# Wider moving columns, dummy f32r matmuls and new step orders in a two-layer transformer kernel

**Profile.** One profiled execution on the slowest core, in us unless ns is written; L12 is line 12 of the kernel. 1 busy time (PEld: TensorE's weight loads), 2 busy tenths in 40 slices (PEclk: granted clock), 3 DMA queues, 4 the chain that ended last, 5 costly groups with the idle time before them and its releaser, 6 DMA issues.

```text
span 3184.9 us, 49468 instructions
## 1 busy us (share of the span) xinstructions
PE 2869.9 (90%) x19424; PEld 2386.1 (75%) x19424; DVE 2181.7 (69%) x5558; ACT 1451.4 (46%) x2369; POOL 487.5 (15%) x246
## 2 busy tenths in 40 slices
PE   5899899998998989999999999989999898999967
PEld 4677778777777877778777787877788777777855
DVE  5367777567777677677676776677666677777665
ACT  3445454354444355454444544455444454444322
POOL 1111111011111011111011111011110111111000
PEclk8899999899999999999997999999899999999978
DMA  2000000000000000000000000000000000000000
GB/s 100 4 1 3 6 3 6 1 3 6 3 6 3 3 4 3 6 3 6 1 3 6 3 6 3 1 6 3 6 2 6 1 3 6 3 6 1 1 4 4
DMA packets 19400, 19.20 MB, mean 6 GB/s; under 512 B 1121, under 2 KB 17889, under 8 KB 19041
## 3 DMA queue, kind: packets, MB, share of 16 engines
q1 hardware_dynamic: 19168, 16.03, 1.5%
HBM read 11.84 MB, written 4.19 MB: 5 GB/s over the span
## 4 chain that ended last, share of the span: by engine, by line
PE 66%; DVE 23%; POOL 5%; issue 3%; ACT 3%; DMA 0%; SPq 0%; POOLq 0%; DVEq 0%; ACTq 0%
PE PS L504 21%; PE PS L584 14%; PE PS L749 10%; PE PS L570 7%; POOL rn L476 3%; DVE ss L954 3%; PE PS L556 3%; POOL prs L481 2%; PE PS L668 2%; PE PS L604 2%; PE PS L646 2%; DVE arena L960 2%; DVE xn L994 2%; PE PS L655 1%; DVE stats L921 1%
## 5 line engine op out<-in xcount | busy, mean ns | idle before, releaser
L901 ACT ACTIVATE arena<-PS 128x512 f32<-128x512 f32 x400 | 238.5, 596 | 726.9 <-PE PS L504 725.3
L584 PEld LDWEIGHTS PS<-vx,pT 128*128 128x128 f32 x4096 | 511.3, 199 | 43.8 <-issue 25.7
L584 PE MATMUL PS<-vx,pT 128*128 128x65 f32 x4096 | 513.9, 281 | 5.4 <-DVE arena L976 3.3
L749 PE MATMUL PS<-WF,arena 128*128 128x128 f32 x3200 | 412.1, 278 | 3.3 <-DVE xr L1195 1.7
L749 PEld LDWEIGHTS PS<-WF,arena 128*128 128x128 f32 x3200 | 386.8, 192 | 34.6 <-issue 24.1
L504 PE MATMUL PS<-xTh,WH 128*128 128x512 f32 x864 | 384.9, 446 | 23.3 <-DVE arena L1174 21.5
L476 POOL TENSOR_TENSOR rn<-ss,half_neg 128x16 f32<-128x16 f32 x128 | 372.5, 2932 | 177.6 <-DVE ss L955 177.6
L1174 DVE SCALAR_TENSOR_TENSOR arena<-arena,PS 128x512 f32<-128x512 f32 x400 | 274.0, 685 | 179.6 <-ACT arena L901 176.4
L811 ACT ACTIVATE pT<-PS 128x1024 f32<-128x1024 f32 x256 | 257.8, 1019 | 256.7 <-PE PS L570 256.7
L481 POOL TENSOR_TENSOR prs<-parg,half_neg 128x8 f32<-128x8 f32 (+1 forms) x64 | 74.5, 1164 | 1862.3 <-DVE parg L1060 860.6
L504 PE MATMUL PS<-xTl,WH 128*128 128x512 f32 x864 | 348.5, 403 | 0.0
(11 more groups left out here) (146 smaller groups left out, 4457.8 us busy)
## 6 DMA issues: line engine op xcount, KB each, us to landing
xin<-in_x SPq DMA_DIRECT2D x32, 128.0 KB, 2.1
out_x<-xr SPq DMA_DIRECT2D x16, 256.0 KB, 2.3
arena<-in_wr SPq DMA_DIRECT2D x7, 512.0 KB, 6.1
WF<-in_wf SPq DMA_DIRECT2D x1, 2240.0 KB, 14.4
arena<-in_wr SPq DMA_DIRECT2D x2, 578.0 KB, 7.2
arena<-in_wr SPq DMA_DIRECT2D x1, 196.0 KB, 7.6
arena<-in_wr SPq DMA_DIRECT2D x1, 144.0 KB, 6.0
VEC<-in_vec SPq DMA_DIRECT2D x1, 128.0 KB, 3.4
```

The source lines that it names most:

```text
L584: last = pe.matmul(bank(A_OUT)[:, c0:c0 + DH + 1], pT[:, g % 3, e, kc, qc * P:qc * P + P], vx[:, kc, 2 * j + e, :], start=(kc == 0), stop= ...
L749: last = pe.matmul(bank(B_ONE)[:, t * P:t * P + P], hid[:, s % 4, t * P:t * P + P], WF[:, m.down_col(s):m.down_col(s) + D], start=(j == 0) ...
L901: act.activation(th[:, s % 2, :], bank(B_TWO), ACT.Tanh, scale=0.5).then_inc(m.th_ready.sem, 1)
```

**Starting point.**

| what | value |
|---|---|
| time, median of 3 runs | 3196.86 us (3184.62 to 3212.89) |
| profiled execution: time, span | 3186.73 us, 3184.9 us |
| mean granted TensorE clock | 0.954 of full speed |
| TensorE matmul busy | 2869.9 us (90%) |
| TensorE weight load busy | 2386.1 us (75%) |
| VectorE busy | 2181.7 us (69%) |
| ScalarE busy | 1451.4 us (46%) |
| GpSimd busy | 487.5 us (15%) |
| chain that ended last | TensorE 66%, VectorE 23%, GpSimd 5%, issue 3%, ScalarE 3% |

**Computes.**

```python
x = x + attn0(layernorm(x))        # q, k normalised per head; softmax(50*tanh(q.k/50)/8) @ v @ Wo
x = x + ffn0(layernorm(x))         # 4-head attention, then shared + top-2 of 8 experts (SwiGLU)
x = x + attn1(layernorm(x))        # theta = 0.5 + 0.2*sigmoid(qk) + 0.15*tanh(qk) + 0.1*relu(qk); softmax(theta) @ v
x = x + ffn1(layernorm(x))         # logits = flat @ Wr.T; top 2 of 8 experts, val * silu(gate) @ W2
```

**Modification.** The values' matmuls of the large attention move 128 columns in place of 65, each into its own 128-column part of the bank (the columns past 65 are the next head's values and aren't read). The routers' matmuls move 128 columns in place of 8. A new step, `warm`, issues two f32r matmuls of 512 columns into a bank that is not in use at that moment; it waits for nothing and nothing reads its result. 22 such steps a unit stand in TensorE's list. The three lists of steps are otherwise put into a new order; the work in a step is the same (shown: all of TensorE's list and one stretch of VectorE's).

```diff
 PE_ORDER = """
-    a_qk:0,0,0 a_qk:0,0,1 f_turn_x a_qk:0,1,0 a_qk:0,1,1 f_project f_scores:0 f_scores:1 a_v:0 f_turn:0 f_turn:1
-    f_scores:2 a_v:1 a_pairs:0,0,0 f_scores:3 f_values:0 a_pairs:0,0,1 f_turn:2 f_turn:3 a_pairs:0,1,0
-    f_values:1 a_pairs:0,1,1 f_out a_scores:0 a_scores:1 m_turn_x:0 a_scores:2 a_values:0 a_scores:3 m_router:0
-    m_up:0,0 a_values:1 m_up:0,1 a_scores:4 a_values:2 a_scores:5 m_down:0,0 a_values:3 m_up:0,2 m_down:0,1
-    a_scores:6 m_up:0,3 m_down:0,2 m_up:0,4 a_values:4 m_down:0,3 m_up:0,5 a_scores:7 m_down:0,4 a_values:5
-    m_up:0,6 a_values:6 m_down:0,5 m_up:0,7 m_down:0,6 m_up:0,8 a_values:7 m_down:0,7 a_turn:1 a_turn_out:0
-    a_turn_out:1 m_down:0,8 a_out:0 a_qk:1,0,0 l_turn_x a_qk:1,0,1 a_qk:1,1,0 l_project a_qk:1,1,1 l_scores:0
-    l_scores:1 a_v:2 a_v:3 a_pairs:1,0,0 l_turn:0 a_pairs:1,0,1 l_values:0 l_turn:1 a_pairs:1,1,0 l_values:1
-    a_pairs:1,1,1 l_out a_scores:8 a_scores:9 a_scores:10 m_turn_x:1 a_values:8 a_scores:11 m_router:1 m_up:1,0
-    a_values:9 m_up:1,1 a_scores:12 m_up:1,2 a_values:10 m_down:1,0 m_up:1,3 a_scores:13 m_up:1,4 a_values:11
-    m_up:1,5 m_down:1,1 m_up:1,6 a_scores:14 m_up:1,7 a_values:12 m_down:1,2 m_up:1,8 a_scores:15 a_values:13
-    m_up:1,9 m_down:1,3 m_up:1,10 a_values:14 m_up:1,11 m_down:1,4 m_up:1,12 m_down:1,5 m_up:1,13 a_values:15
-    m_up:1,14 m_down:1,6 a_turn:0+ a_turn_out:2 a_turn_out:3 m_up:1,15 a_out:1 m_down:1,7
+    a_qk:0,0,0 a_qk:0,0,1 f_turn_x a_qk:0,1,0 f_project a_qk:0,1,1 f_scores:0 f_scores:1 warm:0,0 warm:0,3 a_v:0
+    warm:0,1 f_turn:0 f_turn:1 a_v:1 f_scores:2 warm:0,4 f_scores:3 f_values:0 a_pairs:0,0,0 f_turn:2 f_turn:3
+    a_pairs:0,0,1 f_values:1 a_pairs:0,1,0 warm:3,0 warm:3,2 f_out a_pairs:0,1,1 warm:3,3 warm:3,4 warm:3,1
+    a_scores:0 a_scores:1 a_scores:2 m_turn_x:0 warm:3,6 a_values:0 m_router:0 a_scores:3 m_up:0,0 a_values:1
+    a_scores:4 a_values:2 m_up:0,1 a_scores:5 m_down:0,0 m_up:0,2 a_values:3 a_scores:6 m_down:0,1 m_up:0,3
+    m_down:0,2 a_values:4 m_up:0,4 a_scores:7 m_down:0,3 m_up:0,5 a_values:5 m_down:0,4 m_up:0,6 a_values:6
+    m_down:0,5 m_up:0,7 m_down:0,6 m_up:0,8 a_values:7 m_down:0,7 a_turn:1 a_turn_out:0 a_turn_out:1 m_down:0,8
+    a_out:0 a_qk:1,0,0 l_turn_x a_qk:1,0,1 warm:1,1 a_qk:1,1,0 l_project a_qk:1,1,1 l_scores:0 l_scores:1
+    warm:1,7 a_v:2 warm:1,2 a_v:3 warm:1,4 warm:1,6 warm:1,5 a_pairs:1,0,0 warm:1,3 l_turn:0 warm:1,0
+    a_pairs:1,0,1 l_values:0 l_turn:1 a_pairs:1,1,0 l_values:1 l_out a_pairs:1,1,1 warm:2,2 warm:2,1 warm:2,3
+    a_scores:8 a_scores:9 warm:2,0 a_scores:10 m_turn_x:1 a_values:8 a_scores:11 m_router:1 a_values:9 m_up:1,0
+    a_scores:12 m_up:1,1 a_values:10 m_up:1,2 m_down:1,0 m_up:1,3 a_scores:13 m_up:1,4 a_values:11 m_up:1,5
+    m_down:1,1 m_up:1,6 a_scores:14 a_values:12 m_up:1,7 m_down:1,2 m_up:1,8 a_scores:15 a_values:13 m_up:1,9
+    m_down:1,3 m_up:1,10 a_values:14 m_up:1,11 m_down:1,4 m_up:1,12 m_down:1,5 m_up:1,13 a_values:15 m_up:1,14
+    a_turn:0+ a_turn_out:2 a_turn_out:3 m_down:1,6 m_up:1,15 a_out:1 m_down:1,7
 """
...
-    a_pairs:0,1,0 f_values:1 a_pairs:0,1,1 f_out f_norm f_centre m_turn_x:0 a_values:0 m_router:0 m_top_a:0
-    a_norm:1 m_up:0,0 m_top_b:0 a_values:1 a_centre:1 a_values:2 m_top_c:0 m_up:0,1 m_down:0,0 a_values:3
...
+    f_values:1 a_pairs:0,1,0 f_out a_pairs:0,1,1 f_norm f_centre a_norm:1 m_turn_x:0 a_values:0 m_router:0
+    m_top_a:0 m_top_b:0 m_up:0,0 a_values:1 a_values:2 m_top_c:0 m_up:0,1 m_down:0,0 m_up:0,2 m_down:0,1
...
...
         kT = arena[:, 6144:8192].rearrange("p (j n) -> p j n", j=HP)
         pT = sb("pT", [P, 3, 2, 2, SEQ])
         sq = pT[:, 0:2, :, :, :].rearrange("p a b c d -> p a (b c d)")
-        vx = sb("vx", [P, 2, H, DH + 1])
+        V_COLS = 2 * H * (DH + 1)
+        vx_flat = sb("vx", [P, V_COLS + P - (DH + 1)])
+        vx = vx_flat[:, 0:V_COLS].rearrange("p (t h d) -> p t h d", t=2, h=H)
         xin = sb("xin", [P, T, D])
         xn_a = sb("xn_a", [P, 2, D])
         xTh_a = sb("xTh_a", [P, SEQ], F32R)
...
                     pe.wait_ge(o_normed.sem, o_normed.at(i, g))
                 for qc in range(2):
                     for e in range(2):
-                        c0 = (qc * 2 + e) * (DH + 1)
+                        c0 = (qc * 2 + e) * P
                         for kc in range(2):
-                            last = pe.matmul(bank(A_OUT)[:, c0:c0 + DH + 1], pT[:, g % 3, e, kc, qc * P:qc * P + P],
-                                             vx[:, kc, 2 * j + e, :], start=(kc == 0), stop=(kc == 1))
+                            v0 = (kc * H + 2 * j + e) * (DH + 1)
+                            last = pe.matmul(bank(A_OUT)[:, c0:c0 + P], pT[:, g % 3, e, kc, qc * P:qc * P + P],
+                                             vx_flat[:, v0:v0 + P], start=(kc == 0), stop=(kc == 1))
                 last.then_inc(o_psum.sem, 1)
             def a_turn_out(i, t):
...
                 m = mixtures[k]
                 pe.wait_ge(b_xT.sem, b_xT.at(i, m.norm + 1))
                 for t in range(T):
-                    last = w_rows(bank(B_ONE)[:, t * 8:t * 8 + 8], t, m.router_col, 8)
+                    last = w_rows(bank(B_ONE)[:, t * P:t * P + P], t, m.router_col, P)
                 last.then_inc(m.router_psum.sem, 1)
             def m_up(i, k, s):
...
                                          WF[:, m.down_col(s):m.down_col(s) + D], start=(j == 0), stop=(j == m.parts - 1))
                 last.then_inc(m.y_psum.sem, 1)
+            def warm(i, where, k):
+
+                for _ in range(2):
+                    pe.matmul(bank((A_OUT, SHARED, B_TWO, B_TWO)[where]), WH[:, 0:P], WH[:, 0:512], start=True, stop=True)
+
             pe.wait_ge(ident_ready, 1)
             pe.wait_ge(ones_ready, 1)
...
                 "l_turn_x": lambda i: turn_x(i, 2), "l_project": l_project, "l_scores": l_scores, "l_turn": l_turn,
                 "l_values": l_values, "l_out": l_out,
                 "m_turn_x": lambda i, k: turn_x(i, mixtures[k].norm), "m_router": m_router, "m_up": m_up,
-                "m_down": m_down})
+                "m_down": m_down, "warm": warm})
         @block.scalar
...
             def a_values(i, g):
                 j = g % HP
-                o = bank(A_OUT, 4 * (DH + 1)).rearrange("p (m d) -> p m d", d=DH + 1)
+                o = bank(A_OUT).rearrange("p (m d) -> p m d", d=P)
                 dve.wait_ge(o_psum.sem, o_psum.at(i, g + 1))
                 link(chain_a, i, dve.reciprocal(rd_a[:, g % 2, :], o[:, :, DH]))
                 dve.tensor_tensor(ao[:, :, j * P:j * P + P].rearrange("p q (e d) -> p q e d", e=2),
...
             def m_router(i, k):
                 m = mixtures[k]
-                logits = bank(B_ONE, T * 8)
+                logits = bank(B_ONE).rearrange("p (t n) -> p t n", t=T)[:, :, 0:8]
                 dve.wait_ge(m.router_psum.sem, m.router_psum.at(i, 1))
                 if m.shared:
                     eb = VEC[:, V_EB:V_EB + 8].unsqueeze(1).broadcast_to([P, T, 8])
-                    dve.tensor_tensor(experts_of(0), logits.rearrange("p (t e) -> p t e", t=T), eb, ALU.add)\
+                    dve.tensor_tensor(experts_of(0), logits, eb, ALU.add)\
                        .then_inc(m.logits_read.sem, 1)
                     dve.wait_ge(m.logits_read.sem, m.logits_read.at(i, 1))
                     link(chain_b, i, dve.tensor_reduce(small[:, 6, 0:T], experts_of(0), AX_X, ALU.max))
                     dve.tensor_tensor(experts_of(0), experts_of(0), per_token(6), ALU.subtract).then_inc(m.router_max.sem, 1)
                 else:
-                    dve.tensor_copy(small[:, 2, :], logits).then_inc(m.logits_read.sem, 1)
+                    dve.tensor_copy(small[:, 2, :].rearrange("p (t n) -> p t n", t=T), logits).then_inc(m.logits_read.sem, 1)
             def m_top_a(i, k):
...
             dve.memset(half_neg[:, :], -0.5).then_inc(consts_ready, 1)
             dve.memset(ones[:, :], 1.0).then_inc(ones_ready, 1)
+            dve.memset(vx_flat[:, V_COLS:], 0.0)
             dve.memset(vx[:, :, :, DH:DH + 1], 1.0).then_inc(o_normed.sem, 1)
             dve.memset(touch_a[:, :], 1.0).then_inc(x2_ready.sem, 1)
             dve.memset(touch_b[:, :], 1.0).then_inc(m1.y_added.sem, 1)
```

More of the change, by code:

```diff
@@ L106 @@
+    m_down:1,1 m_up:1,6 a_scores:14 a_values:12 m_up:1,7 m_down:1,2 m_up:1,8 a_scores:15 a_values:13 m_up:1,9
+    m_down:1,3 m_up:1,10 a_values:14 m_up:1,11 m_down:1,4 m_up:1,12 m_down:1,5 m_up:1,13 a_values:15 m_up:1,14
+    a_turn:0+ a_turn_out:2 a_turn_out:3 m_down:1,6 m_up:1,15 a_out:1 m_down:1,7
 """
 ACT_ORDER = """
-    a_qk:0,0,0 a_qk:0,0,1 a_qk:0,1,0 f_project a_qk:0,1,1 f_scores:0 f_scores:1 f_turn:0 a_v:0 f_turn:1 a_v:1
-    f_scores:2 a_pairs:0,0,0 f_scores:3 a_pairs:0,0,1 f_turn:2 f_turn:3 f_norm a_scores:0 a_scores:1 a_scores:2
@@ L111 @@
-    m_top_a:0 m_up:0,0 a_scores:3 m_top_b:0 a_scores:4 m_up:0,1 a_scores:5 m_up:0,2 m_up:0,3 a_scores:6 m_up:0,4
```

(34 more changed lines are left out.)

**Predicted.** The prediction took TensorE to bound the kernel. It summed 3190 - 60 (clock) - 45 (waits) + 45 (dummies) to 3140 us, and with a little from the start forecast 3135 us, 8 times in 10 between 3075 and 3195.

**Effect.** Change in run time: -4.9%.

The changed kernel takes 3045.38 us (median of 4, 3043.77 to 3046.87) against 3204.88 us before in the same comparison; the ratio is 0.9505, with a 95% interval of 0.9445 to 0.9565. The spread shrank too: the four times of before lie 37 us apart, those of after 3 us.

The account below looks back on a forecast made before the run.

Parts of the forecast that it names:

- what the clock gives back: TensorE's clock over the run: of about 146 us of full-speed work lost, some 60 us were expected back.
- what the dummies cost on the path: Dummy matmuls in TensorE's list: about 176 us over 16 units, a quarter of it, 45 us, delaying real work.
- one more score step: Third score step ahead of the first router's transposes: with the dummies, to break up waits, for some 60 us.
- Nearly free: Wider value matmuls of the large attention: sixteen take 1.70 us at 65 or 128 columns, so almost no cost.
- the row that showed the clock at 0.56 with TensorE 92% busy: Profile of before, 1340 to 1350 us: cited as a dip, mostly at 1.2 instead of 2.4 GHz.
- The waits: Transposes at L622 waiting for the normalisations, 49.3 and 41.5 us: the new orders were to take half, 45 us.
- The strongest way to the other side: Waits stay, clock still dips, half the dummies delay work: plus 88 us, about 3280 us; slower by over 1%: 0.10.

**Why the prediction was wrong.**

It forecast faster, 3135 us, and the kernel took 3045. The direction was right, the size too small by 90 us. Two terms of the sum were mis-sized, both to the same side: what the clock gives back (60 us, measured about 107) and what the dummies cost on the path (45 us, measured about 8). Another 10 us are a slip of the sum: 3190 - 60 - 45 + 45 is 3130 and not 3140.

**The cause of the gain.** The main cause is the clock of TensorE, the engine that bounds the kernel. Over the run it was busy for 261.0 us at 1.2 GHz before and for 47.3 us after. The same sixteen value matmuls take 3.60 us at 1.2 GHz and 1.70 us at 2.4 GHz, so half of such time is the estimate of what the low clock cost: 130.5 us became 23.6, which is 107 us of the 143 by which the span fell. The second cause is shorter waits: without the dummies, which fill waits, TensorE's idle time in the 15 passes from the first to the last unit is 173.2 us where it was 224.6, so 51 us less. Against these 158 us stand about 8 for the dummies and 7 of other matmul time.

Of the three parts the new orders alone bring the time to 0.963 of before (3074.2 us), the wide columns alone to 0.982 (3132.2 us), the dummies alone to 0.981 (3127.2 us). They do not add up (116 + 58 + 61 = 235 us, against 145 from the same 3190 us), because all three give back the same clock loss: counted in the same way within the passes, 97.0 us were lost to the clock before, of which the new orders alone leave 33.0, the wide columns alone 32.5, the dummies alone 21.0, and all together 6.0. Orders and wide columns together reach 3048.8 us and leave 11.2; the 3 us that the dummies on top of them bring are within the spread.

**The clock was expected to give 60 us; it gave about 107.** This is the step that failed most. The prediction took the low clock as dips behind long waits, which dummies and one more score step would break up, and it put the wide columns and the rest of the new orders at nothing for the clock. That dips start behind waits is what the trace of before shows: all 23 up to the last unit begin within 5 us of a wait of 1.3 us or more. That dummies break them up holds as well, where nothing else has done it: put alone into the old orders they took 61 us off. But the score step did nothing: with the third score step alone put ahead of the transposes the time stayed at 0.998 of before (0.995 to 1.002), the wait moved one step forward and the dips stayed. And the two parts that were put at nothing return nearly all of the loss by themselves, 97.0 to 11.2 us in the passes without one dummy.

**The wide columns were priced, and not asked what else they do.** "Nearly free" was right: sixteen take 1.70 us at 65 or at 128 columns. But the row that showed the clock at 0.56 with TensorE 92% busy should have raised the question why a busy engine stays slow. In the trace of before the clock stays at 0.50 from 1344 to 1352 us while the engine is 100% busy with scores, 65-column values and 8-column routers. With wide columns alone the run gains 58 us, and 23 dips of up to 20.5 us become 14 of up to 6.8. With only the columns narrow again in the changed kernel, 11 dips begin while the engine is busy, where the changed kernel has none, and the kernel takes 3069.7 us. The Trainium skill, "TensorE: Matmul & The Clock Gate", Part 1, says that "the default state is throttled, and activity releases the throttle". The trace agrees for the fall behind waits (those 23 dips of before), and adds that 100% busy in the records was not enough to release it there.

**The dummies on the path were put at 45 us; they cost about 8.** The passes with dummies are 2.9 us longer than without them, 2741.9 against 2739.0 us, although 5.2 us less are lost to the clock there. TensorE's idle time in them fell by 129.6 us: nearly all dummies fit into waits. The term was too dear by some 37 us.

**The waits were put at 45 us.** About right in sum, in part by luck: with the new orders alone there are 50 us less of idle time in the passes. The waits of the transposes for the normalisations, of which half was to go, fell from 90.8 to 28.8 us there, but the wait of the scores for the scaled keys rose from 10.6 to 52.5 us, and other waits fell.

**The strongest way to the other side**, dips that stay and half of the dummies on the path, did not occur: the dips went, and the dummies cost little.

What stays open: which of the many moved steps in the new orders return the clock (one was tried and did not), and whether the values or the routers account for the wide columns' share; they were not tried apart. Nor were wide columns with dummies in the old orders.

**What to carry to other kernels.**

Where TensorE is busy and the granted clock is at half, look at what it is busy with, not only at the wait before: matmuls with few moving columns whose pace does not hang on the columns can be widened almost for nothing (1.70 us for sixteen either way), and here that alone was worth 1.8%. Dummies, wider matmuls and better orders drew on one and the same loss here, so price them together; the dummies, added last, brought 0.1%, which is within the spread. A step moved ahead in one engine's list alone exchanged one wait for another here (49.3 us gone, 25 us new one step earlier), and no gain in time was shown.

**What the runs showed of the hardware.**

TensorE's clock can stay at 1.2 GHz while its matmul records fill the whole time: 8 us at 100% busy and 0.50 in the trace before, with 65- and 8-column matmuls among the work. It also fell while the engine was busy: with the new orders alone the stretch 1296 to 1298 us is 100% busy at 0.91 and the next at 0.50, right behind 65- and 8-column matmuls. With the new orders and the dummies but narrow columns 11 dips began so, from a clock of 1.00; with wide columns besides there was none up to the last unit.

The run-to-run spread goes with the clock. In one comparison 13 runs of the kernel before lay between 3169.83 us at a mean clock of 0.960 and 3210.96 us at 0.945; after, the four runs lay between 3043.77 and 3046.87 us at 0.989 to 0.990. That the varying dips cause the spread is likely, but only one trace of each kernel was read.
